# Four moves around the change from attention to experts: low halves of the first expert's weights, layer statistics, an early low half of x, and the first gather

## The chip, the cores and the metric

The kernel runs on one core of one Trainium2 chip. The metric is the device time of one execution in microseconds (us), as the median of several runs.

## What is computed

The reference, cut to what matters here (layer norms and projections shortened):

```python
x = x + xattn(layernorm(x), ctx, ctx)          # 16 heads, keys and values from 8 x 77 context rows, causal mask
q, k, v = split(layernorm(x) @ qkv_weight.T)   # each of the 512 positions attends over the 8 sequences
h1 = x + softmax(mask(q @ k.T * scale)) @ v @ proj_weight.T
x2 = layernorm(h1)                             # 4096 tokens of 512
top_p, top_i = top_k(softmax(x2 @ router), 2)
# each of 8 experts takes its first 1280 tokens, padded
fc1 = gelu(x2[rows] @ moe_w1[e])               # 512 -> 1024
out = h1 + scatter_add(rows, fc1 @ moe_w2[e] * top_p)
```

(The block adds its input once more: `x + block(x)`.) All large products of the blocks are made of float32 values split into a high and a low half, in three passes: high by high, low by high, high by low. An array "_hi" is a rounded copy made by ScalarE (ACT), an array "_lo" is the original minus that copy.

## The kernel before, in words

The program has two blocks, one behind the other, with a barrier of all engines between them.

**The main block** (`build_main`) works on 32 tiles of 128 tokens. It is a pipeline written out by hand: each engine has its own program with a loop `for i in range(STEPS)` over 52 steps, and in step i each stage works on the tile `i - lag` (`tile(i, lag)`). `LP` is 4, `FF` is 14, `LATE` is 38. The cross attention of tile t ends in step t + 5, and its rows go to DRAM (`attended_rows`). The second attention needs rows of all eight sequences, so it reads them back: SP loads the tile's `fx` in step f + 12. DVE takes its statistics in step f + 13 (`stats_f`), POOL makes the factors from them (`factors`: L493, L494, L496, L498), and DVE writes the normalized `z` (`norm_z`, L933), which PE turns in step f + 14 (L1103). Queries, keys and values come in step f + 15 (L1229 and L374), the scores in f + 16 (L1194), then softmax (DVE L981 to L983, ACT L724, DVE L1031 and L1032, POOL L570: the "second shares"), product with V (L1203), projection (L374 with `wpj`), its addition to h (DVE L960, step f + 18), the second statistics and `z2` (POOL L484 and L485, DVE L1025), the router's logits (L1235), and the shares of the two best experts in step f + 19 (DVE L1059 and L1061, ACT L768, POOL L578 to L585). SP then writes the token with its shares to DRAM (`normed_tokens`, L444), the skip rows (L450), and then loads the next `fx` (L465), which waits until the skip rows of the tile whose buffer it takes are written. The order of the work is the order of these `if` blocks in each engine's loop; nothing reorders it. Up to step `LATE`, `stats_f` stands near the end of DVE's step and `factors` behind the second shares on POOL; later both stand early.

PSUM has eight banks for all these stages, given out by `psum_plan`; from step `LATE` on some stages share two banks, so PE's projection (L374) waits for DVE's turning of the queries (L1038).

In the last steps three things are fitted in. The choice of experts for 31 tiles (`choose`, L806 to L826) runs on DVE at the starts of steps 45, 46 and 47 and in step 49. The first expert's weights arrive in eight pieces: SP loads piece j into one of two `raw` buffers (`load`, which waits for the low half of piece j - 2), ACT makes the high half one step later (`high`, L1347), POOL the low half of pieces 0 to 5 at the end of that step (`low`, L1353). `FIRST_PIECES` names the steps. Piece 6's low half is DVE's in step 49 (`LATE_LOW`), piece 7's is DVE's in the experts' block. Behind the loop DVE builds the table of rows of each expert (`find_slots`, `one_hots`, `write_rows`, ending with L889), and POOL gathers the rows of the first group of 256 tokens with two indirect DMAs (L607).

**The experts' block** (`build_experts`) works on 40 groups of 256 rows, five for each expert, again in steps, with PE bound by the products of L1582 and L1609. A group is gathered (POOL L1448), turned (PE L1555), scaled and split (DVE L1514 `kept`, L1520, ACT L1492, DVE L1525), multiplied, activated (ACT L1482 and L1484, DVE L1509), multiplied again, scaled (DVE L1537) and added into the output by indirect DMA (POOL L1461). Meanwhile the next expert's pieces are split by ACT and POOL with the same `high` and `low`. DVE opens the block with two memsets (L1541, L1542).

The few lines of the first cross attention that the change touches are the masked softmax: mask (L1004), maximum (L1005), subtraction in two halves (L1017), with a low half of x (`low_normed`, L922) or of the attended values between them.

## Time and profile before

| | us |
|---|---|
| median of 3 runs | 1536.03 |
| lowest and highest of them | 1532.99 and 1536.2 |
| the profiled execution's own time | 1534.42 |
| its span, first to last instruction | 1532.6 |
| PE (matmul) busy | 1460.8, 95% of the span |
| VectorE (DVE) busy | 924.2, 60% |
| GpSimd (POOL) busy | 821.8, 54% |
| ScalarE (ACT) busy | 724.8, 47% |
| mean granted TensorE clock | 0.983 of full speed |

The profile is of one execution. Its page gives busy times and the costliest groups; the trace can be asked for single instructions in order of time, for waits with what released them, and for windows of the span. Times below are us from the start of the span. The main block ends near 792, the experts' block begins at 797.6 and lasts to the end. The idle time that stands in brackets behind an instruction is that of its engine, and the name behind the arrow is what ended it.

### The profile page before, as it was taken

To read this page: it belongs to the slowest core of one execution; us is meant where nothing else is said; L and a number is where in the kernel's file an instruction comes from. 1 tells how busy PE (TensorE), PEld (TensorE's weight loads), DVE (VectorE), ACT (ScalarE), POOL (GpSimd) and SP (SyncE) were. 2 spreads that over 40 slices of the span, in tenths; PEclk is the share of its full clock that TensorE was granted. 3 is DMA by queue.
4 is the path that set the end of the run, shared out by engine and by line. 5 is a ranking of instruction groups with operands and counts; after the bars stand their busy time and mean duration, and the time that the engine had idled before them with its cause. 6 is when DMAs were issued, how large, how long until landed. Compare 5 with 4: busy or idle time off the path is not lost. (4 is left out here: it accounts for less than half of the span.)

```text
span 1532.6 us, 30182 instructions
## 1 busy us (share of the span) xinstructions
PE 1460.8 (95%) x11079; PEld 1303.6 (85%) x11079; DVE 924.2 (60%) x1758; ACT 724.8 (47%) x1467; POOL 821.8 (54%) x942
## 2 busy tenths in 40 slices
PE   8999899999999999899859999999999999999997
PEld 7678788888888888788749989989999889998985
DVE  4876687777778876888665355443332654353362
ACT  4555555655555555566515354433332544343341
POOL 2445555566666656686625365552533776255233
PEclk9999999999999999999959999999999999999999
DMA  7212211122222122222223252443423444243222
GB/s 271 81 64 70 90 56 63 66 73 73 83 77 70 60 67 70 84 83 91 97 71 97 59 125 71 98 110 71 101 53 67 112 112 105 50 112 71 48 35 26
DMA packets 64295, 125.76 MB, mean 82 GB/s; under 512 B 13337, under 2 KB 13721, under 8 KB 63628
## 3 DMA queue, kind: packets, MB, share of 16 engines
q1 hardware_dynamic: 45932, 93.81, 18.2%
q0 software_dynamic: 17920, 29.31, 11.3%
q8 instruction: 102, 1.67, 0.5%
q10 hardware_dynamic: 288, 0.52, 0.1%
q14 instruction: 53, 0.43, 0.1%
HBM read 89.06 MB, written 46.27 MB: 88 GB/s over the span
## 5 line engine op out<-in xcount | busy, mean ns | idle before, releaser
L1582 PE MATMUL hidden_ps<-gT,w 128*128 128x256 f32 x2880 | 354.1, 285 | 8.1 <-ACT hT L1484 3.6
L1582 PEld LDWEIGHTS hidden_ps<-gT,w 128*128 128x128 f32 x2880 | 351.1, 192 | 12.0 <-ACT hT L1484 4.2
L1609 PE MATMUL expert_ps<-w,hT 128*128 128x512 f32 x1440 | 335.7, 392 | 0.0
L1609 PEld LDWEIGHTS expert_ps<-w,hT 128*128 128x128 f32 x1440 | 268.3, 188 | 55.8
L1353 POOL TENSOR_TENSOR w<-raw,w 128x1024 fp32r<-128x1024 f32 x62 | 152.8, 2519 | 248.2 <-ACT w L1347 248.2
L1509 DVE TENSOR_TENSOR hT<-gl,hT 128x512 fp32r<-128x512 f32 x160 | 126.0, 795 | 221.4 <-ACT hT L1484 221.4
L1482 ACT ACTIVATE gl<-hidden_ps 128x512 f32<-128x512 f32 x160 | 95.8, 599 | 299.7 <-PE hidden_ps L1582 261.9
L1461 POOL DMA_INDIRECT out_dram<-og,idx x76 | 123.4, 1624 | 65.1 <-DVE og L1537 45.3
L1537 DVE TENSOR_SCALAR og<-expert_ps,kept 128x512 f32<-128x512 f32 x78 | 58.0, 749 | 159.5 <-PE expert_ps L1609 146.8
L1492 ACT ACTIVATE gT<-yk 128x256 fp32r<-128x256 f32 x160 | 66.9, 418 | 129.0 <-DVE yk L1520 127.0
L1448 POOL DMA_INDIRECT xg<-normed_tokens,idx x78 | 85.9, 1102 | 54.7 <-POOL idx L1443 30.2
L1229 PE MATMUL main_ps<-wqkv_hi,zT 128*128 128x512 f32 x256 | 108.0, 437 | 0.0
L1484 ACT ACTIVATE hT<-hidden_ps 128x512 fp32r<-128x512 f32 x160 | 95.9, 599 | 21.8 <-PE expert_ps L1609 21.8
L1520 DVE TENSOR_SCALAR yk<-gather_ps,small 128x256 f32<-128x256 f32 x160 | 83.0, 540 | 2.9
L972 DVE TENSOR_TENSOR x<-main_ps,xc 128x512 f32<-128x512 f32 x32 | 22.0, 689 | 101.5 <-PE main_ps L374 101.3
L570 POOL TENSOR_TENSOR ctx_then_block<-ctx_then_block,rec 128x512 f32<-128x512 f32 x32 | 33.5, 1048 | 83.0 <-DVE rec L1044 71.6
L374 PE MATMUL main_ps<-xT_hi,wq_hi 128*128 128x256 f32 x256 | 73.8, 288 | 4.3 <-DVE pr L1017 2.9
L521 POOL TENSOR_TENSOR pr<-pr,rec 128x616 f32<-128x616 f32 x64 | 77.1, 1225 | 1.1 <-DVE rec L1088 1.1
L671 ACT ACTIVATE pT<-main_ps 77x512 f32<-77x512 f32 x128 | 66.6, 590 | 14.0 <-PE main_ps L1163 13.8
L1163 PE MATMUL main_ps<-small,pr 128*77 128x128 f32 x512 | 65.0, 277 | 7.5 <-ACT pT L671 6.9
L374 PE MATMUL main_ps<-xT_hi,wq_lo 128*128 128x256 f32 x256 | 72.0, 281 | 0.0
L374 PE MATMUL main_ps<-xT_lo,wq_hi 128*128 128x256 f32 x256 | 72.0, 281 | 0.0
(192 smaller groups left out, 3111.5 us busy)
## 6 DMA issues: line engine op xcount, KB each, us to landing
raw<-L_ffn_moe_w_dram SPq DMA_DIRECT2D x64, 512.0 KB, 3.7
normed_tokens<-h SPq DMA_DIRECT2D x128, 65.0 KB
xa<-x_dram SPq DMA_DIRECT2D x32, 256.0 KB, 2.7
xc<-x_dram SPq DMA_DIRECT2D x32, 256.0 KB, 3.0
attended_rows<-x SPq DMA_DIRECT2D x32, 256.0 KB, 2.1
fx<-attended_rows SPq DMA_DIRECT2D x128, 64.0 KB
out_dram<-fx SPq DMA_DIRECT2D x128, 64.0 KB
fx<-qkv_rows_dram SPq DMA_DIRECT2D x1, 1536.0 KB, 7.3
```

Of the source, the lines that this page charges most:

```text
L374: last = pe.matmul(dst, lhs(l, k), rhs(r, k), start=k == 0 and n == 0, stop=k == KT - 1 and n == 2)
L521: pool.tensor_tensor(shares, shares, bc(rec[:, t % 2, 8 * half:8 * half + 8], 2, [P, 8, SK]), ALU.mult).then_inc(s["shared"], 1)
L1229: last = pe.matmul(bank("qkv", fq, 0), zT[fq % 2][l][:, k, :], wqkv[r][:, k, 0:D], start=k == 0 and n == 0, stop=k == KT - 1 and n == 2)
L1353: pool.tensor_tensor(weight_piece(p, 1, j), raw[:, j % 2, :], weight_piece(p, 0, j).bitcast(F32), ALU.subtract).then_inc(s["w_lo"], 1)
L1448: pool.indirect_dma_start(out=xg[:, g.s % 2, k, :], out_offset=None, in_=z2d[:, :], in_offset=rows(g, k), bounds_check=N - 1, oob_is_err=F ...
L1461: pool.indirect_dma_start(out=out2d[:, :], out_offset=rows(g, k), in_=scaled_rows(g)[:, k, :], in_offset=None, bounds_check=N - 1, oob_is_ ...
L1482: act.activation(gl[:, q % 2, :], pH[:, q, :], ACT.Gelu_apprx_tanh)
L1484: act.activation(hT[g.s % 2][0][:, 2 * q:2 * q + 2, :].rearrange("p f n -> p (f n)"), pH[:, q, :], ACT.Gelu_apprx_tanh).then_inc(s["gelu"], 1)
L1509: dve.tensor_tensor(o[1], gl[:, q % 2, :], o[0].bitcast(F32), ALU.subtract)\
L1520: dve.tensor_scalar(yk[:, k % 2, :].rearrange("p (b n) -> p b n", b=GB), pT[:, :, k * P:(k + 1) * P], ln2w[:, k:k + 1], ln2b[:, k:k + 1], ...
L1582: last = pe.matmul(pH[:, q, f * W:(f + 1) * W], w1[p][l][:, k, cols], xT[g.s % 2][r][:, k, :], start=k == 0 and n == 0, stop=k == KT - 1 a ...
L1609: last = pe.matmul(pY[:, k, :], hT[par][l][:, f, k * P:(k + 1) * P], w2[p][r][:, f, :], start=f == 0 and n == 0, stop=f == FT - 1 and n == 2)
```

## The change

It makes four moves.

1. In steps 5, 7 and 9 the low half of x comes between the mask and the maximum, not between the maximum and the subtraction.
2. `stats_f` on DVE and `factors` on POOL stand at their early place from step 36 on (`EASED` is 35), not from 39 on.
3. POOL's low halves of pieces 0 to 5 come in the middle of the next step, right behind the second shares, and not at the end of the step in which ACT makes the high half. Pieces 3 to 7 are loaded, and their high halves made, one step sooner. DVE makes no low half in step 49; pieces 6 and 7 are both DVE's in the experts' block.
4. The gather of the first group is issued in the experts' block, in front of the copies of row numbers.

```diff
-                groups["gathered"] = [[sem(f"e_gathered{i}_{k}") for k in range(GB)] for i in range(2)]
...
-FIRST_PIECES = {LATE: (0,), LATE + 2: (1,), LATE + 4: (2,), LATE + 6: (3,), LATE + 7: (4,), LATE + 8: (5,),
-                LATE + 9: (6,), LATE + 10: (7,)}
-LATE_LOW = {LATE + 11: 6}
+EASED = NT + LP - 1
+FIRST_PIECES = {LATE: (0,), LATE + 2: (1,), LATE + 4: (2,), LATE + 5: (3,), LATE + 6: (4,), LATE + 7: (5,),
+                LATE + 8: (6,), LATE + 9: (7,)}
+LATE_LOW = {}
...
                 if i <= LATE:
                     residual(f)
-                if i > LATE:
+                if i > EASED:
                     factors(i)
...
                     pool.tensor_tensor(p2, p2, bc(rec2[:, f % 2, :], 2, [P, 16, TB]), ALU.mult)\
                         .then_inc(s["shared2"], 1)
-                if FF < i <= LATE:
+                for j in FIRST_PIECES.get(i - 2, ()):
+                    if j < 6:
+                        weights["low"](pool, 0, 0, j)
+                if FF < i <= EASED:
                     factors(i)
...
-                for j in FIRST_PIECES.get(i - 1, ()):
-                    if j < 6:
-                        weights["low"](pool, 0, 0, j)
             pool.wait_ge(s["xg_cleared"], 1)
-            for n in range(4):
-                pool.wait_ge(z2_out[n], 64 * (NT // 4))
-            pool.wait_ge(s["rows_done"], 1)
-            for k in range(GB):
-                first = table_col(At(0, 0, PER), k)
-                pool.indirect_dma_start(out=groups["xg"][:, 0, k, :], out_offset=None, in_=z2d[:, :],
-                                        in_offset=bass.IndirectOffsetOnAxis(ap=row_table[:, first:first + 1], axis=0),
-                                        bounds_check=N - 1, oob_is_err=False).then_inc(groups["gathered"][0][k], 16)
...
-                if i > LATE:
+                if i > EASED:
                     stats_f(i)
...
                         chained(dve.tensor_tensor(scores, scores, m, ALU.add))
+                        if i % 2 == 1 and i >= LP:
+                            low_normed(i + 1)
                     chained(dve.tensor_reduce(nm[:, :].rearrange("p (b g) -> p b g", b=4), scores, X, ALU.max,
                                               negate=True))
...
-                        if i <= FF and half == (0 if t < S else 1):
+                        if i <= FF and half == (0 if t < S else 1) and not (t < S and i % 2 == 1 and i >= LP):
                             sooner(i + 1)
...
-                if i <= LATE:
+                if i <= EASED:
                     stats_f(i)
...
-                    for k in range(0 if opening else GB):
+                    for k in range(GB):
                         pool.indirect_dma_start(out=xg[:, g.s % 2, k, :], out_offset=None, in_=z2d[:, :],
...
                 if isinstance(c, int) and c == 0 and i == 4:
-                    low(dve, 0, 0, CH - 1)
+                    dve.wait_ge(s["w_lo"], CH - 2)
+                    for j in (CH - 2, CH - 1):
+                        low(dve, 0, 0, j)
```

POOL in step 36, from the skip rows (L504) to the expert shares; `wf`, `rf` and `shift` are the factors, `zT` is z's low half, `vbd` the spread of V, `rec` the second shares. Before:

```order
L504 TENSOR_TENSOR fx<-fx,h 128x512
L541 TENSOR_TENSOR zT<-ctx_then_block,zT 128x512
L549 TENSOR_TENSOR vbd<-ctx_then_block,small 128x512
L570 TENSOR_TENSOR ctx_then_block<-ctx_then_block,rec 128x512
L493 TENSOR_SCALAR wf<-mvf 128x1
L494 TENSOR_SCALAR wf<-mvf 128x1
L496 TENSOR_TENSOR rf<-wf,expo 128x2
L498 TENSOR_SCALAR shift<-mvf,rf 128x1
```

and in the changed kernel:

```order
L504 TENSOR_TENSOR fx<-fx,h 128x512
L493 TENSOR_SCALAR wf<-mvf 128x1
L494 TENSOR_SCALAR wf<-mvf 128x1
L496 TENSOR_TENSOR rf<-wf,expo 128x2
L498 TENSOR_SCALAR shift<-mvf,rf 128x1
L541 TENSOR_TENSOR zT<-ctx_then_block,zT 128x512
L549 TENSOR_TENSOR vbd<-ctx_then_block,small 128x512
L570 TENSOR_TENSOR ctx_then_block<-ctx_then_block,rec 128x512
```

The four factors now stand in front of z's low half and the spread of V.

POOL in step 46, from the second shares to the skip rows of the next step; `w_01<-raw,w_00` is a low half of the first expert's weights, the rows on `work`, `share` and `same` are the expert shares. Before:

```order
L570 TENSOR_TENSOR ctx_then_block<-ctx_then_block,rec 128x512
L578 TENSOR_SCALAR work<-ex 128x1
L580 TENSOR_TENSOR share<-work 128x1
L581 TENSOR_TENSOR share<-ex,share 128x1
L583 TENSOR_SCALAR same<-logits,tops,share 128x8
L585 TENSOR_SCALAR h<-same,share 128x8
L1353 TENSOR_TENSOR w_01<-raw,w_00 128x1024
L504 TENSOR_TENSOR fx<-fx,h 128x512
```

and in the changed kernel:

```order
L570 TENSOR_TENSOR ctx_then_block<-ctx_then_block,rec 128x512
L1347 TENSOR_TENSOR w_01<-raw,w_00 128x1024
L581 TENSOR_SCALAR work<-ex 128x1
L583 TENSOR_TENSOR share<-work 128x1
L584 TENSOR_TENSOR share<-ex,share 128x1
L586 TENSOR_SCALAR same<-logits,tops,share 128x8
L588 TENSOR_SCALAR h<-same,share 128x8
L504 TENSOR_TENSOR fx<-fx,h 128x512
```

The low half has moved in front of the expert shares.

POOL at the change of blocks (L313 is the barrier's branch). Before:

```order
L585 TENSOR_SCALAR h<-same,share 128x8
L607 DMA xg<-normed_tokens,rows 128x520 x2
L313 UNCONDITIONAL_BRANCH
L1430 UNCONDITIONAL_BRANCH
L1452 COPY idx<-rows 128x2
```

and in the changed kernel:

```order
L588 TENSOR_SCALAR h<-same,share 128x8
L313 UNCONDITIONAL_BRANCH
L1424 UNCONDITIONAL_BRANCH
L1442 DMA xg<-normed_tokens,rows 128x520 x2
L1446 COPY idx<-rows 128x2
```

The two gathers stand behind the branch.

## Rows read from the trace of the kernel before

**Rows 1.** The page, part 1: busy us, share of the span, instructions.

```profile
PE 1460.8 (95%) x11079; PEld 1303.6 (85%) x11079; DVE 924.2 (60%) x1758; ACT 724.8 (47%) x1467; POOL 821.8 (54%) x942
```

**Rows 2.** Waits of PE, 610 to 660: us in total, times, longest.

```profile
PE main_ps L1103 <- DVE ctx_then_block L933: 4.4, 3, 1.6
```

**Rows 3.** The change of blocks: timelines, and lines L313, L607 and L1448.

```profile
791.90 0.20 DVE L889 CAST rows<-token 128x80 int32<-128x80 f32 x1
L607 POOL DMA_INDIRECT xg<-normed_tokens,rows x2: 1010/1164/1317, 793.4 to 795.1; - x2
DMA to landing us min/median/max: 2.2/2.9/3.6
DMA to landing us min/median/max: 2.1/3.7/5.0
L313 POOLq DRAIN  x1: 3687/3687/3687, 793.7 to 793.7; - x1
797.70 1.94 PE L1555 MATMUL gather_ps<-small,xg 128*128 128x128 f32 x8 [6.81 <-PEq L313]
798.16 1.76 DVE L1541 MEMSET hidden_ps<- 128x2048 f32 x1 [6.06 <-PEq L313]
800.91 0.16 DVE L1514 TENSOR_SCALAR kept<-xg 128x2 f32<-128x2 f32 x1
```

**Rows 4.** DVE's timeline: the additions of the projection that begin steps 44 to 47.

```profile
709.15 0.69 DVE L960 TENSOR_TENSOR h<-main_ps,h 128x512 f32<-128x512 f32 x1 [1.22 <-PE main_ps L374]
720.91 0.69 DVE L960 TENSOR_TENSOR h<-main_ps,h 128x512 f32<-128x512 f32 x1 [0.15 <-PE main_ps L374]
731.97 0.69 DVE L960 TENSOR_TENSOR h<-main_ps,h 128x512 f32<-128x512 f32 x1 [0.24 <-PE main_ps L374]
743.41 0.69 DVE L960 TENSOR_TENSOR h<-main_ps,h 128x512 f32<-128x512 f32 x1 [0.21 <-PE main_ps L374]
```

**Rows 5.** PE's timeline, step 8: the first query matmul.

```profile
96.39 0.36 PE L374 MATMUL main_ps<-xT_hi,wq_hi 128*128 128x256 f32 x1 [1.07 <-DVE pr L1017]
```

**Rows 6.** DVE's timeline, end of step 37: z is written.

```profile
635.32 0.55 DVE L933 TENSOR_SCALAR ctx_then_block<-fx,mvf,rf 128x512 f32<-128x512 f32 x1 [1.41 <-POOL rf L496]
```

**Rows 7.** Timelines of POOL and DVE: a token done, and statistics two steps on.

```profile
685.12 0.33 POOL L585 TENSOR_SCALAR h<-same,share 128x8 f32<-128x8 f32 x1
698.98 0.69 DVE L785 BATCH_NORM_STATS2 bnf<-fx 128x6 f32<-128x512 f32 x1 [0.76 <-DMA fx<-attended_rows]
```

**Rows 8.** POOL's timeline, step 43: second shares, and a low half.

```profile
705.37 1.05 POOL L570 TENSOR_TENSOR ctx_then_block<-ctx_then_block,rec 128x512 f32<-128x512 f32 x1 [2.51 <-DVE rec L1032]
709.71 2.37 POOL L1353 TENSOR_TENSOR w<-raw,w 128x1024 fp32r<-128x1024 f32 x1
```

**Rows 9.** Timelines of DVE and POOL where both work, in step 39 and in the experts' block.

```profile
658.70 0.64 DVE L1061 TENSOR_TENSOR gap<-tops 128x1 f32<-128x1 f32 x1
658.28 1.05 POOL L570 TENSOR_TENSOR ctx_then_block<-ctx_then_block,rec 128x512 f32<-128x512 f32 x1
817.47 2.08 DVE L1509 TENSOR_TENSOR hT<-gl,hT 128x512 fp32r<-128x512 f32 x1 [3.88 <-ACT hT L1484]
814.24 4.77 POOL L1353 TENSOR_TENSOR w<-raw,w 128x1024 fp32r<-128x1024 f32 x2 [9.66 <-ACT w L1347]
```

**Rows 10.** DVE's timeline, start of step 45: the first of the choices.

```profile
719.58 0.37 DVE L806 TENSOR_TENSOR equal<-logits,tops 128x208 f32<-128x208 f32 x1
```

**Rows 11.** DVE's timeline: steps 46 and 49, and the second group of the experts.

```profile
738.13 0.55 DVE L1025 TENSOR_SCALAR h<-h,mvh,rh 128x512 f32<-128x512 f32 x1 [0.46 <-POOL rh L485]
763.03 1.24 DVE L1353 TENSOR_TENSOR w<-raw,w 128x1024 fp32r<-128x1024 f32 x1 [2.56 <-ACT w L1347]
809.67 0.17 DVE L1514 TENSOR_SCALAR kept<-xg 128x2 f32<-128x2 f32 x1 [3.77 <-PE gather_ps L1555]
```

**Rows 12.** PE's timeline in step 47, and the window 750 to 754 (busy times, PEclk, DMA).

```profile
749.62 0.66 PE L1103 MATMUL main_ps<-small,h 128*128 128x128 f32 x4 [3.24 <-DVE h L1025]
750.00:754.00 4.00, 4.00 (x14) 3.18 (x13) 0.60 (x4) 2.54 (x6) 2.80 (x7) 0.62 0.45 152
```

More of the change, by code:

```diff
@@ L329, in build_main @@
                  "lg_mm lg_evac cleared dve_link pool_link "
-                 "consts_done counted gap gap_exp weighed prefixed blks hots tabled xg_cleared rows_done").split()
+                 "consts_done counted gap gap_exp weighed prefixed blks hots tabled xg_cleared").split()
         s = {n: sem(n) for n in names}
@@ L888, in write_rows @@
                 chained(dve.tensor_tensor(token, token, negative, ALU.add))
-                dve.tensor_copy(row_table[:, :], token).then_inc(s["rows_done"], 1)
+                chained(dve.tensor_copy(row_table[:, :], token))
             for k in range(KT):
@@ L1379, in build_experts @@
         scattered = [sem(f"e_scattered{k}") for k in range(GB)]
-        gathered = groups["gathered"]
+        gathered = [[sem(f"e_gathered{i}_{k}") for k in range(GB)] for i in range(2)]
         block = st.enter_context(nc.Block())
```

## The prediction

> **What bounds the kernel now.** I read the page's busy times first. PE is busy 95% of the span and no other engine above 60% [rows 1], so a change that leaves PE's work alone can win only where PE stands idle. The waits of PE, by window, say where: 4.4 us in three waits for z, in front of the steps 37, 38 and 39, the longest 1.6 [rows 2], and 6.81 us between the two blocks [rows 3]. From step 39 on PE and DVE pass the work round a ring, and DVE's own time sets the step. The timelines of DVE, POOL and SP show that. A step i is marked below by DVE's L960, the addition of the projection: 709.15 is step 44, and 45, 46 and 47 follow at 720.91, 731.97 and 743.41 [rows 4]. Behind 802 us PE hardly waits, so what the expert block gains or loses at its start goes straight into the time.
>
> **x's low half between mask and maximum.** Steps 5, 7 and 9 only. PE's wait before the query matmuls ends with L1017, the first subtraction of the maximum [rows 5]; it comes last there, since the banks of the scores become free with it. Mask, low half, maximum and subtraction are the same four instructions in the other order, so that subtraction ends where it did. 0 us; +0.3 if the low half, 1.4 us earlier, waits some 0.1 us for ACT each time.
>
> **Statistics sooner (steps 36 to 38).** Today DVE takes the statistics last, POOL then works out the factors, for which DVE waits 1.41 us, and z is written at 635.32 [rows 6]. Moved ahead of the second scores, the chain lies beside other work, and PE's three waits, 4.4 us, can go. That is the upper end; the lower is 0, for two reasons. First, POOL's factors now stand before its z low half and its spread of V, and push both by some 2 us onto DVE's L1010 and L1025. Second, the statistics need their rows from DRAM. The token that POOL's L585 finishes is written out, then the skip rows, and only then does SP ask for new fx. From L585's end (685.45) to the statistics that wait 0.76 us for that fx (698.98) it is 13.5 us [rows 7], which is more than one step of 11 to 12 us (the distances in [rows 4]). Shorter steps 37 and 38 run into it. I take the middle, -2.2 us. Behind it the steps 40 and 42 finish their tokens later, because the low half now stands first. Steps 41 and 43 pay 1.3 us for fx today in the waits of DVE. I let the one cancel the other but for 0.2: -2.0 us.
>
> **Low halves behind the second shares.** Six instructions of 2.37 us on POOL leave the ends of the steps 39, 41, 43, 45, 46, 47 for the middles of 40, 42, 44, 45, 46, 47. POOL waits 2.51 us before the shares [rows 8], so POOL itself is not the bound in either place. What they lie beside changes. Today a low half begins as DVE begins L960 (709.71 against 709.15), and what DVE does then reads PSUM or a single SBUF operand: nothing is stretched. Now: shares begin at 705.37 and last 1.05, so the low half runs from 706.4 to 708.8 in that step's terms [rows 8], beside L1061 (gap), L933 (z) and the choices of L806 to L826.
>
> What such company costs stands in [rows 9]. L1061 takes 0.16 us and took 0.64 at 658.70, ending at 659.34, the instant POOL's L570 ended (659.33). L1509 took 2.08 us in place of 0.69 at 817.47, ending 0.54 behind the end of POOL's two low halves (819.01). So DVE stands still until POOL's instruction is over. The Trainium skill has this as a lock, in SBUF — State Buffer, "Who interferes with whom": a Vector instruction with two SBUF inputs, or in a two-port mode, and a GpSimd instruction that reads SBUF hold the same port pair, and whoever starts second blocks fully. By that rule, as by the rows, the move costs; without it the next paragraph's sum is 0.
>
> Steps 40 and 42: L1061 is held until 708.8, L933 (0.55, [rows 6]) ends at 709.3, 0.15 past L960's place: +0.3 for both. Step 44: behind L933 stand three choices of 0.37 to 0.4 us [rows 10], 1.2 in all: 708.8 + 0.5 + 1.2 = 710.5 against 709.15, +1.35. Step 45: three choices without L933, 708.8 + 1.2, +0.8. Step 46: four, 708.8 + 1.6, +1.25; less the 0.46 that L1025 waits for POOL's rh today at 738.13 [rows 11], since no low half stands before it any more: +0.8. Step 47 has no choice behind it: 0. Sum **+3.3 us**, between 0 (nothing held) and +4.0 (the 0.46 not won and a few tenths of idle between the instructions).
>
> **Last two beside the experts.** DVE's low half of 1.24 us at 763.03, for which it has waited 2.56, holds up L960 of step 49 [rows 11]. Without it L960 starts with the end of PE's projection, and what follows ends some 0.9 us sooner by the overlap I read off there: **-0.9 us** (0 to -1.2, its whole length). In the expert block the second group's rows find DVE idle for 3.77 us [rows 11]; one more low half of 1.24 fits in: 0 us, and +1.2 if it did not. SP's first load for expert 1 now waits for DVE's low half, some 6 us later than today, and POOL and ACT take it up only behind the second group's rows: 0 us. The four later loads of expert 0 come a step sooner; nothing waits for them.
>
> **The gather of the first group in the experts' block.** Row numbers are ready at 792.1. POOL issues two gathers (793.4 and 795.1), and its DRAIN, from 793.7 for 3.69 us, holds all engines until 797.6 [rows 3]. DVE's memsets come only then (L1541, then L1542), so `kept` starts at 800.91 behind them, though the transposes ended at 799.6. Now the block ends right behind 792.1, the memsets are over by 795.8 (2.75 us, as from 798.16 to 800.91), and the gathers start 0 to 0.5 us later than today. Landed 2.2 to 2.9 us after its start at 795.3, the shortest and the mean of today's two, the second is transposed by about 799: `kept` at 799.05, **-1.9 us**. If it takes 3.7 us, the median of the later gathers, it is -0.8; their longest, 5.0, would make it +0.5. The Trainium skill gives about 2.0 us fixed per DMA of the GpSimd path (DMA: Bandwidth & Descriptors, "Anatomy of one DMA"); by that page alone it would be -2.0.
>
> **Sum.** 0 - 2.0 + 3.3 - 0.9 - 1.9 = **-1.5 us**. The profiled execution took 1534.4 (span 1532.6 and 1.8 around it), giving 1532.9. The median of the three runs lies 1.6 above it; the four executions average 1534.9, and on that base I forecast **1533.4 us**, no change that a measurement of this kernel can tell (it tells about 0.2%, 3.1 us, from nothing).
>
> **Rivals.** *POOL's low half does not hold DVE there.* For it: no low half of this kind is seen beside L1061 or the choices today. Against: [rows 9]. Then -4.8 us: 1530.1. Chance 0.27; its upper half, with all of z's 4.4, is 1528. The rows speak against it, so it has the smaller chance.
> *The fx rows arrive too late.* Statistics sooner wait for DRAM instead of POOL, the -2.0 vanishes: 1535.4. Chance 0.13. For it: [rows 7].
> *Slower, by PE's clock.* Behind PE's idle stretch of 3.24 us before 749.62 its granted clock has a mean of 0.62 from 750 to 754: 3.0 us at the lower level, 1.2 GHz, which loses 1.5 [rows 12]. Waits of 1.6 us did not bring it [rows 2]. If DVE's stops in the steps 42, 44, 45 and 46 add up with PE's waits for L1025 to stretches like that one, four of them cost 6.0: -1.5 + 6.0 on 1534.9 is 1539.4, slower. Chance 0.1. It decides where PE's idle before z2's transposes becomes as long as in [rows 12]; a stop of 2 us and a wait of 1.3 on top would do.
> The forecast's own case has chance 0.5.
>
> **Numbers.** Faster by over 0.2% needs the first rival or its neighbourhood: 0.32. Slower by over 0.2%: the clock rival and a little of the gather's bad end, 0.11. Within: 0.57. The range takes the first rival's lower half and most of the clock's: 1528.7 to 1538.0; the forecast's case alone 1531 to 1536.
>
> **What would show it.** Right: no PE wait for L933 before steps 37 to 39; L1061 at 2 us or so in the steps 40, 42, 44, 45 and 46, ending with POOL's low half; the way from L960 of step 44 to that of step 47 at some 37 us in place of 34.3; POOL's drain gone and PE's first transposes about 5.5 us behind DVE's L889; DVE's memsets over by then. Wrong: L1061 at 0.16 everywhere; a longer PE wait with a clock below 1.00 behind it in the steps 42 to 46; gathers that land past 799.

## The result, and the profile after

The changed kernel takes 1532.58 us (median of 19 runs, 1530.68 to 1538.56) against 1536.03 before (19 runs, 1532.99 to 1539.23). The ratio is 0.9983, 95% interval 0.9976 to 0.9990: 2.6 us faster, between 1.5 and 3.7. (The ratio is not that of the two medians, which lie 3.45 us apart; everything below goes by the ratio.) A second session gave 0.9977 (0.9968 to 0.9985), 3.5 us. The forecast was 1533.4 and -1.5 us.

The profiled execution of the changed kernel is the slowest of its 19, 1538.56 us with a span of 1536.7. Where its first 240 us went is shown further down; what follows compares distances between instructions in each trace, not their times from the start.

**DVE at the gap.** The timeline of DVE in step 44 of the changed kernel (start, duration, instruction; in brackets the idle time before it), and POOL's beside it:

```profile
721.87 0.17 DVE L1053 MAX8 tops<-logits 128x8 f32<-128x8 f32 x1
722.07 1.52 DVE L1055 TENSOR_TENSOR gap<-tops 128x1 f32<-128x1 f32 x1
723.51 0.54 DVE L925 TENSOR_SCALAR ctx_then_block<-fx,mvf,rf 128x512 f32<-128x512 f32 x1
723.97 0.36 DVE L798 TENSOR_TENSOR equal<-logits,tops 128x208 f32<-128x208 f32 x1
...
720.17 1.05 POOL L570 TENSOR_TENSOR ctx_then_block<-ctx_then_block,rec 128x512 f32<-128x512 f32 x1 [1.96 <-DVE rec L1026]
721.17 2.40 POOL L1347 TENSOR_TENSOR w<-raw,w 128x1024 fp32r<-128x1024 f32 x1
```

A subtraction of one column, 0.16 us elsewhere, takes 1.52: it begins 0.9 us behind POOL's low half and ends at 723.59, with it (723.57). It does so in the steps 40, 42, 44, 45 and 46, and nowhere else; the trace before has 0.16 in all of them, and 0.64 once, in step 39 [rows 9]. The additions of the projection, which answer to [rows 4]:

```profile
712.19 0.69 DVE L952 TENSOR_TENSOR h<-main_ps,h 128x512 f32<-128x512 f32 x1 [1.23 <-PE main_ps L374]
725.18 0.69 DVE L952 TENSOR_TENSOR h<-main_ps,h 128x512 f32<-128x512 f32 x1
736.86 0.69 DVE L952 TENSOR_TENSOR h<-main_ps,h 128x512 f32<-128x512 f32 x1
748.94 0.69 DVE L952 TENSOR_TENSOR h<-main_ps,h 128x512 f32<-128x512 f32 x1
761.47 0.69 DVE L952 TENSOR_TENSOR h<-main_ps,h 128x512 f32<-128x512 f32 x1 [5.28 <-PE main_ps L374]
770.01 0.69 DVE L952 TENSOR_TENSOR h<-main_ps,h 128x512 f32<-128x512 f32 x1 [2.80 <-PE main_ps L374]
```

From step 44 to 47 it is 36.75 us, where it was 34.26. PE's projection no longer ends last before the additions of steps 45 to 47 (no idle time of DVE stands before them); DVE's own lateness does. From 48 to 49 it is 8.54 us; before it was 9.46, with DVE's low half of [rows 11] in between.

**PE before steps 37 to 39.** The waits of PE from 600 to 700 us in the changed kernel are these two lines (total, times, longest); the line for z of [rows 2] is gone:

```profile
PE main_ps L374 <- DVE ctx_then_block L1032: 2.6, 4, 0.9
PE main_ps L1097 <- DVE h L1019: 2.4, 3, 1.0
```

The three steps are 1.25, 0.45 and 0.44 us shorter, 38.77 us in place of 40.91 for the three. What comes late next is DVE's z2 (L1019), for which PE now waits 0.97 us in step 37 and 0.98 in step 38. DVE and then POOL in front of the first of these waits:

```profile
631.42 1.60 DVE L1004 TENSOR_TENSOR aT_lo<-ctx_then_block,aT_hi 128x512 fp32r<-128x512 f32 x1 [0.70 <-ACT aT_hi L721]
632.95 1.27 DVE L1019 TENSOR_SCALAR h<-h,mvh,rh 128x512 f32<-128x512 f32 x1
...
631.19 1.29 POOL L541 TENSOR_TENSOR zT<-ctx_then_block,zT 128x512 fp32r<-128x512 f32 x1
632.43 1.50 POOL L549 TENSOR_TENSOR vbd<-ctx_then_block,small 128x512 f32<-128x512 f32 x1
```

and the same place before:

```profile
628.01 0.85 DVE L1010 TENSOR_TENSOR aT_lo<-ctx_then_block,aT_hi 128x512 fp32r<-128x512 f32 x1 [0.70 <-ACT aT_hi L729]
628.78 1.28 DVE L1025 TENSOR_SCALAR h<-h,mvh,rh 128x512 f32<-128x512 f32 x1
...
627.02 1.29 POOL L541 TENSOR_TENSOR zT<-ctx_then_block,zT 128x512 fp32r<-128x512 f32 x1
628.27 1.51 POOL L549 TENSOR_TENSOR vbd<-ctx_then_block,small 128x512 f32<-128x512 f32 x1
```

POOL's factors now stand ahead of its low half of z (L541), which therefore begins 0.23 us before DVE's low half of the attended values (L1004) and not 0.99 before it. DVE's instruction takes 1.60 us in place of 0.85 (0.69 in later steps without such company). The scaling behind it (L1019) is held in both kernels, 1.27 us in place of 0.54.

**The change of blocks**, DVE, POOL and PE in order, which answers to [rows 3]:

```profile
797.66 0.20 DVE L881 CAST rows<-token 128x80 int32<-128x80 f32 x1
798.87 1.76 DVE L1537 MEMSET hidden_ps<- 128x2048 f32 x1 [1.01 <-PEq L313]
800.80 0.91 DVE L1538 MEMSET expert_ps<- 128x1024 f32 x1 [0.16 <-issue]
805.13 0.17 DVE L1508 TENSOR_SCALAR kept<-xg 128x2 f32<-128x2 f32 x1 [3.42 <-PE gather_ps L1551]
...
799.54 1.32 POOL L1442 DMA_INDIRECT xg<-normed_tokens,rows  x1 [18.77 <-issue]
801.16 1.01 POOL L1442 DMA_INDIRECT xg<-normed_tokens,rows  x1 [0.30 <-issue]
...
803.13 1.97 PE L1551 MATMUL gather_ps<-small,xg 128*128 128x128 f32 x8 [6.48 <-DMA xg<-normed_tokens,rows]
```

POOL's long drain is gone (its DRAIN takes 0.29 us at 780.6), the barrier is over 1.0 us behind the cast, and the memsets end 3.4 us before `kept`. From the cast to `kept` it is 7.47 us, where it was 9.01. PE's wait has the new name "DMA" and is hardly shorter, 6.48 us in place of 6.81: PE's transposes begin 5.47 us behind the cast, where it was 5.80. So 0.33 us of the 1.54 come from PE; the rest is that DVE's memsets no longer end behind the transposes.

### The profile page after: what moved, and what is told of

Read it like the earlier page. It is cut to its first block and busy times, and to the rows that moved or that the text cites. A ratio compares the mean times of both kernels' runs of the same rounds, so it can differ in the third digit from the quotient of the medians.

```text
span 1536.7 us, 30184 instructions
## 1 busy us (share of the span) xinstructions
PE 1465.8 (95%) x11079; PEld 1306.7 (85%) x11079; DVE 932.1 (61%) x1758; ACT 725.5 (47%) x1467; POOL 819.8 (53%) x942
## 5 line engine op out<-in xcount | busy, mean ns | idle before, releaser
L964 DVE TENSOR_TENSOR x<-main_ps,xc 128x512 f32<-128x512 f32 x32 | 22.0, 689 | 102.6 <-PE main_ps L374 102.4
```

## The experiments

Each kernel was timed beside the kernel before on one chip, in four sessions (the changed kernel; e1 to e4; e5 to e8; e9 to e11), so two kernels of different sessions are compared through their ratios; "ratio" is to that, with its 95% interval, and "us" is the ratio's distance from 1 times 1536. The table gives, from each kernel's trace, distances between starts of DVE's instructions. "x 1-9" and "x 9-12" are from the first to the ninth and from there to the twelfth addition of x (L972 before, L964 in the changed kernel; the expectations name these tiles by steps 4, 11 and so on), "36-39", "39-48" and "48-49" between the additions of the projection of those steps, "kept" from the cast of the row numbers to the first `kept`, "end" from there to the end of the span.

| kernel | ratio | us | x 1-9 | x 9-12 | 36-39 | 39-48 | 48-49 | kept | end |
|---|---|---|---|---|---|---|---|---|---|
| before | 1 | 0 | 89.80 | 44.97 | 40.91 | 105.86 | 9.46 | 9.01 | 731.69 |
| changed | 0.9983 (0.9976-0.9990) | -2.6 | 90.16 | 47.77 | 38.77 | 110.80 | 8.54 | 7.47 | 731.57 |
| e9, changed again | 0.9977 (0.9968-0.9985) | -3.5 | 90.22 | 46.64 | 38.69 | 111.81 | 8.53 | 7.50 | 730.98 |
| e1, gather alone | 0.9990 (0.9981-0.9998) | -1.5 | 89.88 | 43.45 | 40.95 | 105.92 | 9.47 | 7.58 | 730.93 |
| e2, statistics alone | 0.9981 (0.9970-0.9992) | -2.9 | 89.97 | 43.43 | 38.65 | 105.38 | 9.89 | 9.05 | 731.23 |
| e3, third move alone | 1.0022 (1.0011-1.0033) | +3.4 | 89.86 | 47.76 | 40.94 | 109.73 | 8.54 | 8.94 | 731.81 |
| e8, third move, POOL's low halves in the old place | 0.9999 (0.9990-1.0008) | -0.2 | 89.85 | 46.64 | 40.94 | 106.29 | 8.54 | 8.98 | 731.39 |
| e4, changed, low halves in the old place | 0.9958 (0.9945-0.9971) | -6.5 | 90.15 | 45.03 | 38.69 | 105.57 | 8.53 | 7.46 | 731.30 |
| e5, changed, x as before | 0.9984 (0.9973-0.9994) | -2.5 | 89.96 | 43.43 | 38.69 | 109.30 | 8.54 | 7.51 | 731.43 |
| e10, e4 with x as before | 0.9958 (0.9946-0.9970) | -6.5 | 89.92 | 45.17 | 38.67 | 105.74 | 8.53 | 7.55 | 730.79 |
| e11, gather and statistics only | 0.9961 (0.9948-0.9973) | -6.0 | 89.93 | 43.45 | 38.66 | 105.64 | 9.47 | 7.63 | 730.47 |
| e6, low halves done twice | 1.0052 (1.0037-1.0068) | +8.0 | 90.16 | 45.02 | 38.72 | 119.62 | 10.37 | 7.14 | 731.31 |
| e7, low halves behind the gap | 1.0009 (0.9999-1.0018) | +1.4 | 90.08 | 45.03 | 38.67 | 114.14 | 8.53 | 7.22 | 731.29 |

### Each part alone

**e1, the gather alone.** POOL's two gathers go from the end of the main block to the experts' block:

```diff
-            pool.wait_ge(s["rows_done"], 1)
-            for k in range(GB):
...
-                    for k in range(0 if opening else GB):
+                    for k in range(GB):
```

> The kernel before with the fourth move alone: the first group's gather issued in the experts' block. Sum theory (the four moves add up as the two traces divide them): the way from the cast of the row numbers to the first kept goes from 9.01 to about 7.5 us, and the time falls by 1.5 us, to -1.5 +- 0.7 (ratio 0.9990). Rival (the wait only changes its name: what the memsets lose is taken back when the second group's rows come later): no change, within 0.5 us, with the second group's kept as far behind the cast as before (17.8 us).

Measured -1.5 us, and 7.58 us from the cast to `kept`. The rival falls by its own sign: the second group's `kept` comes 7.58 + 7.77 = 15.35 us behind the cast, where it was 9.01 + 8.76 = 17.77. The time alone (-2.9 to -0.3) would not quite exclude it.

**e2, the statistics alone.**

```diff
+EASED = NT + LP - 1
...
-                if i > LATE:
+                if i > EASED:
                     factors(i)
...
-                if i > LATE:
+                if i > EASED:
                     stats_f(i)
...
```

> The kernel before with the second move alone: statistics and factors early from step 36. Sum theory: the additions of the projection of steps 36 to 39 stand 38.8 us apart, not 40.9, PE has no wait for z before steps 37 to 39, and the time falls by 2.1 us (ratio 0.9986). Rival (tokens and fx rows hold the ring, so what is won before step 39 is lost in fx waits of DVE in steps 40 to 47): these waits grow by 1 to 2 us in sum and the time falls by under 0.7 us.

Measured -2.9 us. The three steps take 38.65 us, 2.26 less, and the steps 39 to 48 are not longer but 0.48 shorter. The fx waits of DVE there are one of 0.90 us, where the kernel before had 0.53 and 0.76. The rival (a give-back through the ring of tokens and rows) does not happen.

**e3, the third move alone, and e8, the same with POOL's low halves where they were.** e3:

```diff
-LATE_LOW = {LATE + 11: 6}
+LATE_LOW = {}
...
                         .then_inc(s["shared2"], 1)
+                for j in FIRST_PIECES.get(i - 2, ()):
+                    if j < 6:
+                        weights["low"](pool, 0, 0, j)
...
-                for j in FIRST_PIECES.get(i - 1, ()):
-                    if j < 6:
-                        weights["low"](pool, 0, 0, j)
...
-                    low(dve, 0, 0, CH - 1)
+                    dve.wait_ge(s["w_lo"], CH - 2)
+                    for j in (CH - 2, CH - 1):
+                        low(dve, 0, 0, j)
```

with the new table of pieces; e8 has the new table, `LATE_LOW = {}` and DVE's two low halves, and leaves the lines on POOL alone.

> The kernel before with the third move alone: low halves behind the second shares, pieces 3 to 7 a step sooner, pieces 6 and 7 on DVE in the experts' block. Sum theory (POOL's low half holds DVE's subtraction for the gap until it is over): that subtraction takes 1.5 us in steps 40, 42, 44, 45 and 46 in place of 0.16, steps 39 to 48 become 4.5 to 5 us longer, step 49 is 0.9 shorter, and the time rises by 3.5 to 4 us (ratio 1.0025). Rival (the profiled execution of the changed kernel exaggerates it, since its timed runs lie lower: PE's slack in steps 44 to 47 covers most of the stop): below +1.5 us.

> The kernel before with pieces 3 to 7 a step sooner and without DVE's low half in step 49 (pieces 6 and 7 both on DVE in the experts' block), POOL's low halves at the ends of their steps as before. Sum theory: the additions of the projection of steps 48 and 49 stand 8.53 us apart, not 9.46, and the time falls by 0.9 us (ratio 0.9994). Rival (the earlier loads disturb the fx rows, or DVE's second low half in the experts' block delays the second group): no gain, and the second group's kept comes up to 1.2 us later behind the first.

e3 is 3.4 us slower, with the gap at 1.51 to 1.53 us in the same five steps; its steps 39 to 48 are 3.9 us longer, less than the 4.5 to 5 expected. Against e8 the place alone costs 3.5 us by the ratios, and 109.73 - 106.29 = 3.4 by the traces. e8 wins the 0.9 us of step 49 (8.54) and gives 0.57 of it back between steps 44 and 47 (34.83 in place of 34.26). Its time, -0.2 us between -1.5 and +1.2, can be told neither from nothing nor from the -0.9 expected. The second group's `kept` comes 8.63 us behind the first, not later than before (8.76): DVE's second low half is hidden there.

The gap is not the only instruction that stands still in e3. In the steps 41 and 43, which have no low half of their own, DVE's low half of the attended values takes 1.74 and 1.32 us in place of 0.69, beside POOL's low half of z, and these steps take 12.76 and 12.75 us (11.74 and 12.91 in e8, the second with 1.10 us of waiting for fx).

### The parts undone

**e4, the changed kernel with POOL's low halves in the old place**, and **e10**, the same with x as before.

```diff
-                for j in FIRST_PIECES.get(i - 2, ()):
-                    if j < 6:
-                        weights["low"](pool, 0, 0, j)
...
+                for j in FIRST_PIECES.get(i - 1, ()):
+                    if j < 6:
+                        weights["low"](pool, 0, 0, j)
```

> The changed kernel with one thing put back: POOL's low halves at the ends of their steps, with the loads still one step sooner and nothing of DVE's in step 49. Sum theory: no stop of DVE at the gap, steps 39 to 48 as in the kernel before (105.9 us), and the time lies 4.5 us below the kernel before (ratio 0.9971) and so about 2 us below the changed kernel. Rival (the earlier place lets the high halves and loads run freely, the stop is covered): the same time as the changed kernel, 0.9983, or more.

> Second and fourth move, pieces 3 to 7 a step sooner and no DVE low half in step 49, with the first move and the move of POOL's low halves left out. Sum theory: the changed kernel less the 3.5 us of the low halves and the 0.3 us of the first move: 1529 to 1530 us, ratio 0.9957, as the kernel with the low halves at the steps' ends. Rival (that kernel's 0.9958 was a lucky draw): 0.997 or more.

Both stand at 0.9958, 6.5 us below the kernel before and some 3 to 4 below the changed kernel. For e4 that is 2 us more than the 4.5 expected; e10 was expected there, after e4. Here DVE in step 44 of e4, with the choice's instructions at their own length, and POOL's low half 0.5 us behind the start of the addition:

```profile
718.45 0.37 DVE L798 TENSOR_TENSOR equal<-logits,tops 128x208 f32<-128x208 f32 x1
718.85 0.38 DVE L801 TENSOR_TENSOR equal<-equal,consts 128x208 f32<-128x208 f32 x1
719.26 0.37 DVE L802 TENSOR_REDUCE first<-equal 128x26 f32<-128x208 f32 x1
719.79 0.69 DVE L952 TENSOR_TENSOR h<-main_ps,h 128x512 f32<-128x512 f32 x1 [0.16 <-PE main_ps L374]
...
720.32 2.37 POOL L1347 TENSOR_TENSOR w<-raw,w 128x1024 fp32r<-128x1024 f32 x1
```

This low half at the end of step 44 is new, since the pieces come a step sooner. Behind it POOL's low half of z falls just ahead of DVE's L1004, and that is the 0.57 us that e8, e4 and e10 lose between the steps 44 and 47 (1.77 or 1.78 us in all three, 0.69 before):

```profile
724.93 1.78 DVE L1004 TENSOR_TENSOR aT_lo<-ctx_then_block,aT_hi 128x512 fp32r<-128x512 f32 x1 [0.70 <-ACT aT_hi L721]
...
724.87 1.29 POOL L541 TENSOR_TENSOR zT<-ctx_then_block,zT 128x512 fp32r<-128x512 f32 x1
```

**e11, gather and statistics only**, with the table and DVE's low half in step 49 as before.

> The kernel before with the second and the fourth move only, the table of pieces and DVE's low half in step 49 as before. Sum theory: -2.2 and -1.5, ratio 0.9976, some 0.4 to 0.9 us over the one with the pieces sooner. Rival (the sooner pieces bring nothing in sum, as their single run said): the same as that one, within 0.3 us.

0.9961 against 0.9958: 0.5 us apart by the ratios, with e10 the faster, and 0.3 by the medians, with e11 the faster. Each interval reaches 1.9 us to either side, so the time decides neither for the rival (within 0.3 us) nor for the 0.4 to 0.9 us that the sooner pieces were to bring. The traces lean to the second: from step 39 to 49 it is 115.11 us in e11, 114.27 in e10 and 114.10 in e4. What the times do show is that two of the four moves carry nearly the whole gain; -6.0 is more than the -3.7 expected.

**e5, the changed kernel with x as before.**

```diff
-                        if i % 2 == 1 and i >= LP:
-                            low_normed(i + 1)
...
```

> The changed kernel with the first move undone: x's low half again between maximum and subtraction. What the traces say: the additions of x (DVE, between the tile on step 4 and that of step 11) stand 90.15 us apart in the two kernels with the move and 89.85 in the four without, so the move costs 0.3 us; here 89.85, and a time that can't be told from the changed kernel's (ratio 0.998). Rival (the earlier low half helps through the banks of the scores): the time rises by 1 us or more against the changed kernel.

0.9984 against 0.9983: no difference in time. In the traces "x 1-9" is 90.08 to 90.22 in the five kernels with the early low half and 89.80 to 89.97 in the eight without, 0.25 us between the means. The timeline of DVE in step 7 of the changed kernel shows where it comes from:

```profile
94.15 0.69 DVE L914 TENSOR_TENSOR xT_lo<-main_ps,xT_hi 128x512 fp32r<-128x512 f32 x1 [0.15 <-ACT xT_hi L634]
```

The low half, now earlier, waits 0.15 us for ACT's high half, here and in steps 5 and 9; before it came with no wait.

### What holds DVE

**e6, the low half done twice.** The same instruction once more in front of it, with the same output.

```diff
+                        pool.wait_ge(weights["counts"]["w_hi"], j + 1)
+                        link(pool, "pool_link", linked,
+                             pool.tensor_tensor(weights["piece"](0, 1, j), weights["raw"][:, j % 2, :],
+                                                weights["piece"](0, 0, j).bitcast(F32), ALU.subtract))
                         weights["low"](pool, 0, 0, j)
...
```

> The changed kernel with POOL's low half done twice, one behind the other, behind the second shares of steps 40, 42, 44 to 47 (the second writes the same values again). Theory of a full stop (DVE's subtraction for the gap stands still until POOL's instructions are over): it takes about 3.9 us (1.5 + 2.4) in the steps 40, 42, 44, 45 and 46, steps 39 to 48 grow by 10 to 14 us over the changed kernel's 110.8, and the time is some 12 us above the changed kernel's (ratio 1.006). Rival 1 (a stop only until the first of POOL's instructions ends): 1.5 us for the subtraction, with the next DVE instruction held in its place. Rival 2 (shared bandwidth, no stop): 1.5 us, nothing else held, and the time rises by under 3 us.

DVE and then POOL in step 44:

```profile
723.41 1.53 DVE L1059 TENSOR_TENSOR gap<-tops 128x1 f32<-128x1 f32 x1
724.87 0.53 DVE L929 TENSOR_SCALAR ctx_then_block<-fx,mvf,rf 128x512 f32<-128x512 f32 x1
725.32 2.53 DVE L802 TENSOR_TENSOR equal<-logits,tops 128x208 f32<-128x208 f32 x1
...
722.52 2.40 POOL L576 TENSOR_TENSOR w<-raw,w 128x1024 fp32r<-128x1024 f32 x1
725.00 2.62 POOL L1351 TENSOR_TENSOR w<-raw,w 128x1024 fp32r<-128x1024 f32 x1
```

The first rival holds, though the time, 10.6 us above the changed kernel, comes near the 12 of the full stop: what is held is the next instruction, for as long. The gap is let go at the end of POOL's first instruction (724.94 against 724.92). z's normalization then runs at its own 0.53, across the start of the second, and the choice's first instruction of two operands stands still until that one ends (727.85 against 727.62). So it is a stop for each instruction of POOL. Shared bandwidth does not fit: one column takes 1.53 us and ends with POOL's instruction, while z's 512 columns keep their 0.53, and the time rose by 10.6 us and not by under 3.

**e7, the low half behind the gap.**

```diff
+                        pool.wait_ge(s["gap"], tile(i, FF + 5) + 1)
                         weights["low"](pool, 0, 0, j)
```

> The changed kernel with POOL's low half waiting until DVE's subtraction for the gap is done, so that it runs beside what comes next on DVE. Theory 1 (any DVE instruction that reads SBUF is held): z's normalization, one SBUF operand and two columns of scalars, takes about 2.4 us in place of 0.55 in steps 40, 42 and 44. Theory 2 (only an instruction with two SBUF operands of full size is held): z's normalization keeps 0.55, the first choice instruction of two operands behind it takes up to 2.4 us in steps 44, 45 and 46, and steps 40 and 42 lose nothing. By theory 2 the stops of 44 to 46 are as long as in the changed kernel or 0.5 us longer each: the time is that of the changed kernel, within 1.5 us.

DVE from the gap on in step 44, then the last choices of step 46, each with POOL's low half beside it:

```profile
721.58 0.55 DVE L926 TENSOR_SCALAR ctx_then_block<-fx,mvf,rf 128x512 f32<-128x512 f32 x1
722.04 2.55 DVE L799 TENSOR_TENSOR equal<-logits,tops 128x208 f32<-128x208 f32 x1
...
721.71 2.65 POOL L1348 TENSOR_TENSOR w<-raw,w 128x1024 fp32r<-128x1024 f32 x1 [1.09 <-DVE gap L1056]
...
747.32 0.37 DVE L803 TENSOR_REDUCE first<-equal 128x26 f32<-128x208 f32 x1
747.73 2.04 DVE L806 TENSOR_TENSOR hot<-first,consts 128x208 f32<-128x208 f32 x1
...
747.08 2.46 POOL L1348 TENSOR_TENSOR w<-raw,w 128x1024 fp32r<-128x1024 f32 x1 [1.09 <-DVE gap L1056]
```

Theory 2 holds for these steps: the instructions that stand still have two operands in SBUF. The reduction of one operand begins while POOL is at work and takes its own 0.37 us. z's scaling, one operand, keeps 0.55, but it had begun 0.13 us before POOL, and here it is POOL that is longer: 2.65 to 2.67 us in the three steps with the scaling (40, 42, 44), 2.45 and 2.46 in 45 and 46, 2.37 to 2.40 alone. Whether a scaling that begins second is stopped, e7 can't show; the other traces do. In step 37 DVE's L1025, a scaling of the same form and size as z's, begins 0.51 us behind POOL's L549 and takes 1.28 us, ending 0.3 behind it (the rows above, 628.78 and 628.27), and it is so in steps 37 and 38 of every trace. So theory 1 has a part of the truth: a scaling is stopped too, when it comes second. The rule of the Trainium skill on the shared port pair (SBUF — State Buffer, "Who interferes with whom") says this: two SBUF inputs contend with POOL's reads, a reduction never does, a scaling can by its two-port mode, and whoever comes second waits. The rows agree: 2.55 and 2.04 us for the first, 0.37 for the second, 1.28 for the third, and POOL's 0.3 us for whoever comes second. That it is the two-port mode that makes the scaling contend, no row shows.

The time was missed: it is +1.4, 4 us above the changed kernel, not within 1.5 (e7's steps 39 to 48 are 3.3 us longer than the changed kernel's). The stops of 44 to 46 are longer than I had them (40.23 us from step 44 to 47), and POOL's tokens, finished later, bring the ring to bear. DVE waits for fx 2.79 us in step 42, and 1.57 two steps on:

```profile
715.12 0.69 DVE L781 BATCH_NORM_STATS2 bnf<-fx 128x6 f32<-128x512 f32 x1 [2.91 <-DMA fx<-attended_rows]
```

This row is from e6, where POOL finishes its token later still, and DVE waits 3.69 and 2.91 us for fx. The give-back that the prediction looked for behind the statistics exists, but belongs to a late token.

### The first 240 us

**e9, the changed kernel once more, unaltered.**

> The changed kernel once more, unaltered. What the traces so far say: kernels with the same code up to step 35 differ by 4.4 us between the tiles' additions of x on steps 12 and 15 (43.4 to 47.8), by PE's granted clock between 180 and 200 us, and the profiled execution of the changed kernel had the longest of these. So this trace may show 43.4 or 45.0 there, a span of 1530 to 1534, and in steps 39 to 48 again 109.3 to 110.8 with 1.5 us for the gap in five steps. Time as before: ratio 0.998. Rival: the 47.8 belongs to the change and comes again.

Two of its expectations failed: the span is 1535.6 us, not 1530 to 1534, and the steps 39 to 48 take 111.81, not 109.3 to 110.8. The time and the gap (1.51 to 1.53 us in the five steps) came as expected. It has 46.64 in "x 9-12". The column takes values from 43.4 to 47.8, and kernels with the same code in that place have different ones: before 44.97, e1 43.45, e3 47.76. It goes with PE's granted clock. The window from 180 to 200 us (length, PE busy and instructions, granted clock, DMA share, GB/s) of the changed kernel, of the kernel before, and of e1:

```profile
180.00:200.00 20.00, 18.25 (x148) 0.81 0.17 53
```

```profile
180.00:200.00 20.00, 18.25 (x176) 0.98 0.17 53
```

```profile
180.00:200.00 20.00, 18.25 (x178) 1.00 0.16 53
```

All follow the same wait of 3.0 us of PE, for ACT's turned shares (L671 before) at about 178 us, and another of 1.7 us at 184 to 187. How long the lower level, 1.2 GHz, lasts behind it changes from one execution to the next; in e1 it does not come at all. This is 2.8 us of the 4.1 by which the changed kernel's profiled span lies above the one before. The same showed once in the steps. In e9, DVE waits 1.25 us for fx in step 43, PE then waits 0.77 and 0.89 us within two microseconds, and the next window (busy times of PE, its weight loads, DVE, ACT and POOL, then granted clock, DMA share, GB/s) has a mean clock of 0.57:

```profile
708.00:712.00 4.00, 4.00 (x12) 3.06 (x11) 1.47 (x6) 1.45 (x3) 1.80 (x6) 0.57 0.60 175
```

and DVE waits for the end of the projection, where 1.23 us stood in the first trace:

```profile
712.33 0.69 DVE L952 TENSOR_TENSOR h<-main_ps,h 128x512 f32<-128x512 f32 x1 [2.77 <-PE main_ps L374]
```

That step took 14.61 us, 1.6 more than the 12.97 of the first trace.

## Why the prediction was right, and where its sizes were off

The time lies in the range, 0.8 us from the forecast, and the likeliest case is the one that came: DVE held by POOL's low half, the other moves paying for it. That the time is so near is in part luck: the base of 1534.9 lies 1.1 us under the 1536.03 that the kernel before has in 19 runs, and the gain was forecast too small by 1.1 to 2. "No change" by 0.2% (3.1 us) was given 0.57; the two sessions have -2.6 and -3.5, on either side of that line. The true gain is probably larger than the -1.5 of the sum. By its terms:

- **x's low half**, 0, "+0.3 if it waits some 0.1 us for ACT each time": the condition holds, 0.15 us in the trace, +0.25 in the stretch. Too small to show in the time of a run.
- **Statistics sooner**, -2.0 out of 0 to -4.4: 2.1 to 2.3 us in the stretch, in every kernel with the move; -2.9 (-1.2 to -4.6) by e2's runs. Of the two reasons for less than 4.4, the first came true: POOL's low half of z and spread of V, pushed back by the factors, hold DVE's L1004 (1.60 us in place of 0.85) and L1019, and PE waits 0.97 and 0.98 us for z2. The second, the fx rows, takes nothing back (e2). The middle was a choice, not a sum, and that it fits so well is luck.
- **Low halves behind the second shares**, +3.3: by the times, e3 against e8 gives +3.5, the changed kernel against e4 +3.8 and, in one session, e9 against e10 +2.9. The gap takes 1.52 us, not the "2 us or so" of the prediction's list. The step 44 to 45 grows by 1.23 (12.99 against 11.76; predicted 1.35), 45 to 46 by 0.62 (0.8), 46 to 47 by 0.64 (0.8). The steps 40 and 42 pay -0.05 and +0.13 (0.15 each predicted). Two places were left out. The steps 41 and 43 are 0.42 and 0.40 longer than before, by waits for fx (0.45 and 1.15 us) and by a held L1004 (1.18 us in step 41, 1.70 and 1.72 in the two steps of e5); the prediction had let these waits cancel but for 0.2. And step 47 pays the 0.3 to 1.2 that I had at 0: PE's wait before z2 there is 4.08 us in place of 3.24 [rows 12], and the projection behind it runs at the lower clock (0.50 from 756 to 760 us, where it was 0.62 from 750 to 754 us before). So the clock rival is true in small: the stretch that was there became longer, and once (e9) a new one came, for 1.6 us. Four new ones did not.
- **The last two beside the experts**, -0.9: 9.46 became 8.54, as read off the trace. What I left out is that pieces a step sooner put a POOL low half at the end of step 44, which costs 0.57 between 44 and 47 in the old place (e8, e4, e10). What is left is 0.4 us in e8's stretches and 0.8 to 1.0 in those of e10 and e4 against e11; no time here is fine enough to tell that from nothing.
- **The gather**, -1.9: -1.5 by e1. `kept` comes 1.5 us sooner (7.47 to 7.63 in most traces). I had the gathers 0 to 0.5 us later against the cast and they are 0.34 later (1.88 against 1.54). What I had wrong is which gather PE waits for: I reckoned from the second, with 2.2 to 2.9 us, and PE begins 3.59 us behind the start of the first (3.57 to 3.74 in e9, e1, e4, e5, e10 and e11), as long as the first one's landing took before, the 3.6 of [rows 3]. 1.88 + 3.59 + 1.97 for the transposes is the 7.47 but for 0.03. The trace has no landing of its own for these gathers. Behind it there may be 0.4 us more: "end" has a mean of 731.1 in the nine kernels with the move and 731.5 in the four without, with the second group's `kept` nearer to the first in most; single traces overlap (730.5 to 731.6 against 731.2 to 731.8).

The first rival, DVE not held, is refuted: 1.52 us five times. Its number, -4.8, nevertheless lies inside the intervals of e4, e10 and e11, which leave that move out and reach -6.5, -6.5 and -6.0.

**What stays open.** The parts timed alone add up to -1.5 - 2.9 + 3.4 = -1.0 us. The whole has -2.6 and -3.5, and the two gaining moves together have -6.0 in e11, not -4.4. Each interval is 1 to 2 us wide on either side, so this is no contradiction, but it all leans one way. The traces' stretches do not show the missing 1.5 us, and the two traces of the changed kernel show no gain at all. Leaving out "x 9-12", their spans are 1.3 us longer than the one before, where e11, e10 and e4 are 5.1 shorter, e2 2.3, e5 1.7, e1 1.6 shorter, e8 0.3 and e3 3.1 longer, all within 1.5 us of their times; e7 and e6 are 4.7 and 11.2 us longer, some 3 more than their times. By the traces the place of the low halves costs 5.2 (changed against e4) and 6.1 us (e9 against e10), by the times 3.8 and 2.9. The profiled executions of the changed kernel were both 4 to 6 us above its median, in part by the clock of the first 200 us, of step 47 and, in e9, of step 43; whether the share of such executions differs between kernels was not measured.

## What to carry to other kernels

A helper engine's idle time is not free room for any instruction: look at what the bounding engine does in those microseconds, operand by operand. Here 2.4 us of POOL beside DVE's single-operand and PSUM work held nothing, and the same 2.4 us a little earlier, in a place where POOL had nothing to do, stopped a one-column subtraction of DVE for 1.4 us, five times. Look also at what stands behind the moved instruction on the helper: four factors of POOL moved ahead, or a low half in a new step, pushed POOL's next instruction onto one of DVE's and cost up to 1.1 us there. And when several moves are made together, time them apart: two of these four carried a gain of 6 us, and one took half of it back.

## What the runs showed of the hardware

- POOL's instruction of two SBUF operands stops a DVE instruction of two SBUF operands until its end, whatever its size (0.16 became 1.52; 0.37 became 2.55), and DVE is let go between two such instructions of POOL (e6). A scaling from SBUF to SBUF that begins second is stopped as well (0.54 became 1.27 or 1.28, in every trace). A reduction of one operand is not (0.37 as alone). Where DVE's scaling began first, POOL's was 0.3 us longer (2.65).
- The same program up to step 35 differs by 4.3 us between executions in one stretch, "x 9-12", by how long PE's granted clock stays at its lower level behind one wait of 3.0 us, and another of 1.7: from not at all (e1) to some 10 us in the changed kernel, an estimate from the clocks of its windows (0.81 to 1.00 as the mean from 180 to 200 us). One profiled execution is no measure for a difference of 3 us; its stretches are.
